# Attention scores as f32 products on 32-row tiles of masked q and k, interleaved with the products for the row maxima

## What was changed

The three bf16 parts, the scratch in HBM, the stacks and the split of the maxima are gone. The columns of q and k are laid out by `spread_weights` so that the 128 partitions of a group hold four heads of 32 rows, 16 of each of the two maps. `parts` copies q and k twice (`qm`, `km`), each time multiplied by a column that leaves one map's rows and makes the others zero; in `km` one of these rows is one, and in `qm` the DMA of the maxima fills it. A product is now f32 on one 32-row tile, with 128 weight columns and 256 moving columns. In the loop `scores_and_maxima` issues, for each of two maps, two products of scores on two tiles and two of maxima, of another batch, on the other two; both maxima banks and both score banks of the unit must be free before its first product. The orders of all engines are new, and in the feed-forward stage the second half of the last product is issued after a turn instead of ahead of it.

```diff
+def place(d, r):
+    return d % 2, 2 * (d // 2 % 2 == 0) + r
...
+FILLS = [("kv first", 0), ("kv second", 0), ("max 12", 2), ("max 13", 2), ("max 14", 2), ("max 15", 2), ("turn 1", 2),
+         ("q first", 0), ("q second", 0), ("max 0", 1), ("max 1", 1), ("max 2", 1), ("max 3", 1), ("max 4", 1),
+         ("max 5", 1), ("max 6", 1), ("max 7", 1), ("max 8", 1), ("max 9", 1), ("turn 0", 1), ("max 10", 1),
+         ("max 11", 1)]
...
-            spl = sb("spl", [P, 2, 3, NG * L], BF16)
-            rest = sb("rest", [P, 2, NG * L])
-            qst = sb("qst", [P, 2, NG * SLOTS, L], BF16)
-            kst = sb("kst", [P, 2, NG * SLOTS, L], BF16)
+            own = sb("own", [P, 2])
+            ownw = sb("own_wide", [P, 2 * HG])
+            unit = sb("unit", [P, 2])
+            qm = sb("qm", [P, 2, 2, NG, L])
+            km = sb("km", [P, 2, 2, NG, L])
             nm = sb("nm", [P, 2, NT, NG * SLOTS])
-            mrow = sb("mrow", [2 * SLOTS, NG, L], BF16)
-            nmh = sb("nmh", [P, NG, NT, 2, SLOTS], BF16)
+            mrow = sb("mrow", [SLOTS, NG, L])
...
-                    def write_parts(b):
...
-                    def load_stacks(b):
...
                     def max_row(b, g):
                         par = b[1] % 2
                         sp.wait_ge(S["row_copied"], at(b, 2, g + 1))
-                        sp.dma_start(qst[SROWS:KROWS, par, g:NG * SLOTS:NG, :], mrow[:, g, :]).then_inc(s_mrow[g][par], 16)
+                        for w in range(2):
+                            first = FH * (1 - w)
+                            sp.dma_start(qm[first:P:DH, par, w, g, :], mrow[w * HG:(w + 1) * HG, g, :]
+                                         ).then_inc(s_mrow[g][par], 16)
...
-                    def maximum(ring, b, j):
-                        n, _, _, before = ring.plan[f"max {j}", b[1]]
-                        free(ring, before)
+                    def rows(r):
+                        return slice(r * DH, (r + 1) * DH)
+                    def wait_for_maxima(ring, b, d):
+                        for j in (2 * d, 2 * d + 1):
+                            free(ring, ring.plan[f"max {j}", b[1]][-1])
+                        if d == 0:
+                            pe.wait_ge(S["parts_ready"], at(b, 4, 4))
+                    def maximum(ring, b, d, w):
                         par = b[1] % 2
-                        g, t, pair = j // 8, j // 4 % 2, j % 4
-                        if j % 8 == 0:
-                            pe.wait_ge(s_stack[g][par], atp(b, 32))
-                        for i in range(2):
-                            m = slot(g, pair * 2 + i)
-                            last = mm(rg[:, n % 2, i * L:(i + 1) * L], qst[0:SROWS, par, m, t * P:(t + 1) * P],
-                                      kst[0:SROWS, par, m, :])
-                        last.then_inc(S["ring_filled"], 1)
+                        for r in range(2):
+                            n = ring.plan[f"max {2 * d + r}", b[1]][0]
+                            t, tile = place(d, r)
+                            last = mm(rg[:, n % 2, w * L:(w + 1) * L], qm[rows(tile), par, w, d // 4, t * P:(t + 1) * P],
+                                      km[rows(tile), par, w, d // 4, :])
+                            if w == 1:
+                                last.then_inc(S["ring_filled"], 1)
+                    def maxima(ring, b, d):
+                        wait_for_maxima(ring, b, d)
+                        for w in range(2):
+                            maximum(ring, b, d, w)
                     def turn_row(ring, b, g):
                         n, _, _, before = ring.plan[f"turn {g}", b[1]]
                         free(ring, before)
-                        pe.wait_ge(S["max_split"], at(b, 2, g + 1))
+                        pe.wait_ge(S["ring_drained"], ring.drained(ring.plan[f"max {8 * g + 7}", b[1]][1]))
                         for t in range(NT):
-                            last = nc.tensor.transpose(rgh[0:2 * SLOTS, n % 2, t * P:(t + 1) * P],
-                                                       nmh[:, g, t].rearrange("p a s -> p (a s)"), identh[:])
+                            last = turn(rg[0:SLOTS, n % 2, t * P:(t + 1) * P], nm[:, b[1] % 2, t, g * SLOTS:(g + 1) * SLOTS])
                         last.then_inc(S["ring_filled"], 1)
...
-                    def scores(b, u):
...
+                    def wait_for_scores(b, u):
                         if u == 0 and first_of_all(b):
                             for copied in s_wc:
                                 pe.wait_ge(copied, len(turns) // 2)
                         if u % 4 == 0:
-                            pe.wait_ge(s_mrow[g][par], atp(b, 16))
+                            pe.wait_ge(s_mrow[u // 4][b[1] % 2], atp(b, 32))
+                        if b[0] is not None or 16 * b[1] + 2 * u > 0:
+                            pe.wait_ge(S["exp_done"], at(b, 16, 2 * u))
+                    def score(b, u, w):
+                        par = b[1] % 2
+                        g, i, kt = u // 4, u // 2 % 2, u % 2
                         for half in range(2):
-                            if b[0] is not None or 16 * b[1] + 2 * u + half - 1 > 0:
-                                pe.wait_ge(S["exp_done"], at(b, 16, 2 * u + half - 1))
-                            for j in range(2):
-                                m = slot(g, (2 * half + j) * 2 + i)
-                                last = mm(ex[:, half, j * L:(j + 1) * L],
-                                          kst[0:KROWS, par, m, kt * P:(kt + 1) * P],
-                                          qst[0:KROWS, par, m, :])
-                            last.then_inc(S["scores_done"], 1)
+                            tile = 2 * i + half
+                            last = mm(ex[:, half, w * L:(w + 1) * L], km[rows(tile), par, w, g, kt * P:(kt + 1) * P],
+                                      qm[rows(tile), par, w, g, :])
+                            if w == 1:
+                                last.then_inc(S["scores_done"], 1)
+                    def scores(b, u):
+                        wait_for_scores(b, u)
+                        for w in range(2):
+                            score(b, u, w)
+                    def scores_and_maxima(ring, b, u, c, d):
+                        wait_for_scores(b, u)
+                        wait_for_maxima(ring, c, d)
+                        for w in range(2):
+                            score(b, u, w)
+                            maximum(ring, c, d, w)
...
                     def tick(t, ring):
+                        b0, b1, b2, b3, b4, b5 = [back(t, age) for age in (0, 1, 2, 3, 4, 5)]
+                        sums(b3, 0)
+                        keys_values(ring, b0)
+                        pe.wait_ge(S["squared"], at(b4, 2, 2))
+                        turn_x2(b5, 0)
+                        pe.wait_ge(S["h2_ready"], at(b4, 1, 1))
                         turn_x1(b1, 1)
+                        scores_and_maxima(ring, b3, 6, b2, 6)
                         project_q(b1, 1)
+                        scores_and_maxima(ring, b3, 7, b2, 7)
+                        pe.wait_ge(S["x2T_copied"], at(b5, 1, 1))
                         project_k(b1, 0)
+                        turn_row(ring, b2, 1)
+                        sums(b3, 1)
+                        queries(ring, b0)
+                        pe.wait_ge(S["parts_ready"], at(b1, 4, 2))
+                        mixed(b0, 0, 1)
+                        scores_and_maxima(ring, b2, 0, b1, 0)
+                        sums(b3, 2)
+                        pe.wait_ge(S["parts_ready"], at(b1, 4, 4))
+                        mixed(b0, 1, 0)
                         sums(b3, 3)
+                        attend(b3, 4)
+                        attend(b3, 5)
+                        attend(b3, 6)
+                        attend(b3, 7)
+                        scores_and_maxima(ring, b2, 1, b1, 1)
+                        pe.wait_ge(S["y_ready"], at(b0, 2, 1))
+                        project_v(b1, 1)
+                        project_out(b0, 0)
+                        scores_and_maxima(ring, b2, 2, b1, 2)
                         attend(b2, 0)
+                        pe.wait_ge(S["h0_ready"], at(b0, 1, 1))
+                        turn_attended(b3, 0)
                         attend(b2, 1)
+                        scores_and_maxima(ring, b2, 3, b1, 3)
+                        pe.wait_ge(S["v_copied"], at(b1, 1, 1))
+                        project_wo(b3, 1)
+                        scores_and_maxima(ring, b2, 4, b1, 4)
                         attend(b2, 2)
+                        turn_row(ring, b1, 0)
+                        scores_and_maxima(ring, b2, 5, b1, 5)
                         attend(b2, 3)
...
-                    def high_part(b, side, bank):
+                    def parts(b, side, bank):
+                        if first_of_all(b) and side == 0:
+                            act.wait_ge(s_own, 4)
```

(262 more changed lines are left out.)

857 lines of the change are left out of this document (259 added, 598 removed), and 30 rows, old and new, of tables (FIRST_FILLS, LAST_FILLS).

## The program it belongs to

```python
def attn(x, Wq, Wk, Wv, norm_w, Wo, bo, diff_weight):    # x: 16 batches x 256 tokens x 256
    b, s, e = x.shape; H, F = 8, 16
    qs = (x @ Wq.T).reshape(b, s, H, 2, F)
    ks_ = (x @ Wk.T).reshape(b, s, H, 2, F)
    vs = (x @ Wv.T).reshape(b, s, H, 32)
    scores = jnp.einsum('bqhif,bkhif->ibhqk', qs, ks_) * F ** -0.5   # 2 maps x 8 heads, 256 x 256, contraction of 16
    atts = jax.nn.softmax(scores, axis=-1)
    o = jnp.einsum('bhqk,bkhe->bqhe', atts[0] - diff_weight * atts[1], vs)
    rms = rsqrt(mean(o * o, axis=(-2, -1)) + eps)
    return ((o * rms * norm_w).reshape(b, s, e) @ Wo.T + bo) * (1 - diff_weight)

def reference(x, ...):
    h = tok(x, ...)                        # token mixer with exponential weights, output product, norm
    h = h + attn(layernorm(h), ...)
    return h + ffn(layernorm(h), ...)      # 256 -> 704 -> 256 with fake-quantised activations and weights
```

## Where the time went without the edit

| | |
|---|---|
| device time, median of 3 runs | 678.94 us (675.82 to 678.99) |
| the profiled execution | 680.21 us, span 678.4 us |
| busy: TensorE (PE) / its weight loads (PEld) | 609.6 us (90%) / 371.7 us (55%) |
| busy: VectorE (DVE) / GpSimd (POOL) / ScalarE (ACT) | 539.1 us (79%) / 442.4 us (65%) / 390.0 us (57%) |
| DMA | 68.23 MB, mean 101 GB/s |

### Its profile

How to read it: one execution, slowest core, us unless ns; L and a number is a source line. 1 busy time by engine, 2 the same in 40 slices (tenths; PEclk the granted TensorE clock), 3 DMA queues, 4 the chain that set the end, 5 groups by cost and what they waited for, 6 DMA issues and landing times. The chain is left out here.

```text
span 678.4 us, 14381 instructions
## 1 busy us (share of the span) xinstructions
PE 609.6 (90%) x4549; PEld 371.7 (55%) x4549; DVE 539.1 (79%) x1003; ACT 390.0 (57%) x738; POOL 442.4 (65%) x540
## 2 busy tenths in 40 slices
PE   5276889999999999999999999999998996888896
PEld 3153656565767666666657676666654543222243
DVE  2867487887888797979888887979877745899885
ACT  1541346554655556555556555565546554998693
POOL 6225377786878878787968788787876682666100
PEclk9759699999999999999999999999999999999999
DMA  7407253635536272635355362726154300000024
GB/s 229 133 22 196 75 114 112 140 115 83 165 78 164 57 185 70 147 115 102 129 95 164 79 167 51 186 70 147 66 123 133 58 1 0 2 0 1 0 95 155
DMA packets 95479, 68.23 MB, mean 101 GB/s; under 512 B 5073, under 2 KB 95185, under 8 KB 95441
## 3 DMA queue, kind: packets, MB, share of 16 engines
q1 hardware_dynamic: 95440, 67.75, 38.5%
HBM read 38.11 MB, written 29.36 MB: 99 GB/s over the span
## 5 line engine op out<-in xcount | busy, mean ns | idle before, releaser
L1560 DVE TENSOR_REDUCE nm<-rg 128x2 f32<-128x512 f32 x256 | 165.1, 684 | 22.5 <-PE rg L502 20.6
L1198 ACT ACTIVATE pr<-ex 128x512 f32<-128x512 f32 x256 | 138.5, 593 | 71.9 <-PE ex L502 69.2
L1974 POOL TENSOR_TENSOR pair<-pr 128x1024 f32<-128x1024 f32 x64 | 151.1, 2360 | 7.6 <-ACT pr L1198 7.4
L502 PE MATMUL rg<-kst,qst 96*128 96x256 bf16 x512 | 92.7, 279 | 10.2 <-DVE nm L1560 6.7
L502 PE MATMUL ex<-qst,kst 98*128 98x256 bf16 x512 | 78.7, 273 | 1.1 <-ACT pr L1198 0.6
L502 PE MATMUL osum<-pr,vs 128*32 128x256 f32 x1024 | 75.3, 388 | 1.6 <-DVE tt L1588 1.6
L502 PEld LDWEIGHTS rg<-kst,qst 96*128 96x128 bf16 x512 | 37.8, 98 | 64.8 <-DVE nm L1560 42.4
L502 PE MATMUL gen<-ewt,ekv 128*128 128x256 f32 x256 | 63.2, 392 | 0.1
L502 PEld LDWEIGHTS ex<-qst,kst 98*128 98x128 bf16 x512 | 44.9, 97 | 25.0 <-issue 11.1
L1600 DVE RECIPROCAL yw<-yw 128x256 f32<-128x256 f32 x32 | 56.1, 1753 | 1.1
L1999 POOL TENSOR_TENSOR spl<-rest,spl 128x512 bf16<-128x512 f32 x32 | 37.1, 1159 | 29.2 <-ACT spl L1261 28.7
(11 more groups left out here) (165 smaller groups left out, 1250.3 us busy)
## 6 DMA issues: line engine op xcount, KB each, us to landing
split_scratch<-spl SPq DMA_DIRECT2D x32, 384.0 KB, 2.9
qst<-split_scratch SPq DMA_DIRECT2D x32, 384.0 KB, 5.8
kst<-split_scratch SPq DMA_DIRECT2D x32, 384.0 KB, 7.2
split_scratch<-spl SPq DMA_DIRECT2D x32, 256.0 KB, 2.7
xts<-in_xt SPq DMA_DIRECT2D x16, 256.0 KB, 2.8
xns<-in_xn SPq DMA_DIRECT2D x16, 256.0 KB, 3.1
split_scratch<-spl SPq DMA_DIRECT2D x32, 128.0 KB, 2.0
out_h<-x2t SPq DMA_DIRECT2D x7, 512.0 KB, 2.9
```

Of the source, the lines that this page charges most:

```text
L502: return nc.tensor.matmul(o, a, b, start=start, stop=stop)
L1198: nc.scalar.activation(pr[:, u % 4, 2 * half:2 * half + 2, :], ex[:, half, :], ACT.Exp, scale=float(FH) ** -0.5).then_inc(S["exp_done"], 1)
L1560: nc.vector.tensor_reduce(nm[:, b[1] % 2, j // 4 % 2, c:c + 2], rg[:, n % 2, :].rearrange("p (s k) -> p s k", s=2), AX.X, ALU.max, negate= ...
L1974: nc.gpsimd.tensor_tensor(ps2[:, m % 2], pr[:, 2 * m % 4], pr[:, 2 * m % 4 + 1], ALU.add).then_inc(S["pair_ready"], 1)
```

## Timing with the edit

Run time went up by 13.2%.

The kernel became slower: 767.88 us (763.82 to 770.7) against 678.94, ratio 1.132 with a 95% interval of 1.123 to 1.142. The profiled execution has a span of 761.7 us, 83.3 us more than before.

What follows compares the result with a forecast made beforehand. The prediction took TensorE to bound the loop, with VectorE just as full after the change. Ten loop batches near 27.5 us save 36 us and six at the ends about 10 more, giving 632 us, range 612 to 657.

Steps and rivals of the forecast that it cites:

- a second step, the length of a batch: In the loop, a batch was to fall from 31.16 us to near 27.5, giving 36 us over ten batches.
- TensorE bounds the kernel where the change acts: In the loop, TensorE was taken as the bound, busy 276.61 of 280 us from 200 to 480 us.
- What is removed, put at 10.6 us a batch: Per batch, 64 bf16 products go: 32 of maxima at 6.4 us with idle time, 32 of scores at 4.2 us.
- What is put in, 64 products at 0.07 us, 4.6 us a batch: Per batch, 64 f32 products on 32-row tiles cost about 4.6 us, if four tiles overlap as well as two.
- The six batches outside the loop, put at 10 us less: At the ends, scratch stores and loads and GpSimd splits leave the way to the first scores, saving about 10 us.
- A batch limited by VectorE at 27.5 us: In the loop, VectorE at 25.2 us is as full as TensorE and waits for each unit's fill, so near 27.5.
- The strongest way to a slower kernel, 764 us: Row tiles don't overlap, 64 products take 16 us against 10.6, 16 batches add about 85 us; slower by over 0.5%: 0.08.

## Review

### Why the prediction was wrong

**The main cause.** The forecast was 632 us, and 767.88 was measured. The change was to save time of TensorE, and it saved none. Its f32 products take 8.6 us of TensorE's time a batch where four share the array, against 8.2 for the bf16 ones that they replace, and twice as long where they share it by two, ahead of and behind the loop; the waits of the new orders come on top. With bf16 products on the same tiles, in the same order and with the same waits, the kernel took 684.53 us. So 83 of the 136 us between forecast and result go with the price of the f32 products. The other 52.5 go with a second step, the length of a batch.

**TensorE bounds the kernel where the change acts: right.** Before, it was busy 276.92 of 280.32 us over nine batches of the loop; afterwards 291.64 of 317.01. A unit of the loop is four products of scores and four of maxima, issued together on four tiles. Putting the maxima on the tiles that the scores use made it 0.86 us longer and the kernel 838.69 us.

**What is removed, put at 10.6 us a batch: too much.** The busy time of the group of maxima holds the ends of matmuls that overlap the next ones, and of the 10.2 us of idle time counted with it only 1.6 fell between 250 and 480 us. Summed from each start to the start of the next work, the 64 bf16 products took 8.2 us a batch.

**What is put in, 64 products at 0.07 us, 4.6 us a batch: this step failed.** The price was read from 16 records of the profile that took 1.16 us, as if they were 16 products. They were eight; an f32 product is two records. They also had 128 moving columns and shared the array by two, where the new ones have 256 and share it by four; that these two differences cancel is luck. In the loop eight units of 1.07 us make 8.6 us a batch, no less than the 8.2 that went. TensorE's busy time for a batch rose from 30.8 to 32.4 us instead of falling to 25. Only 0.4 us of this rise are the products themselves; 1.2 us are spread over its other products and turns, and why these became longer was not tested.

A product on 32 rows is no shorter than one on 128: four records on four tiles start every 0.215 us, and eight records on the full array take 1.83 us up to the start of the next work, 0.23 each. The Trainium skill says the same in "TensorE: Matmul & The Clock Gate", section "Why this matters for your kernels": one matmul of K=32 takes as long as one of K=128, and the gain is that tiles run side by side; the trace agrees. It says in "FP8 and Floating Point Precision", section "TensorE Precision Notes", that true FP32 is four passes through the array. The trace agrees roughly: a unit of f32 products is four groups of four records, 0.215 us apart, 0.86 us in all; in bf16 it is two groups, 0.12 us apart, 0.24 us, which makes 3.6 times. So in the loop the four tiles only pay back the f32 price, and nothing is left as a gain.

**The six batches outside the loop, put at 10 us less: wrong, some 44 us more.** Head and tail became 48 us longer, with the loop's tenth batch in them. The same price was used as if four tiles were always side by side. Outside the loop 72 units of scores or of maxima stand without a partner on the other two tiles, and at a granted clock of 1.00 most take 0.96 to 1.07 us for half of a loop unit's work. By an estimate from these times that is about 35 us more than if they were paired (72 at some 1.02 us against 36 at 1.07). With half of the products of these units left out, the kernel took 736.43 us, the head 10.9 and the tail 16.7 us less. What makes up the other 9 us was not found. Leaving out the scratch in HBM, 50 of the 68 MB moved, showed no gain of its own: head and tail of the kernel with bf16 products, which does without it too, were within 0.6 us of before. That the new waits hide a gain there is not excluded.

**A batch limited by VectorE at 27.5 us: also wrong, and apart from the price.** VectorE's busy time came as forecast, 25.4 us a batch for 25.2, but it did not set the batch. With bf16 products, which took 2.6 us a batch and so less than the forecast price, TensorE was busy 26.8 us, near the forecast 25; a batch still took 31.5, and the kernel was 52 us above the forecast. The waits were foreseen, but about 4.8 us of idle time on TensorE a batch was not counted, and VectorE was not full either, at 226.8 of 283.8 us. When VectorE's reductions of the maxima also took half of the keys, a batch still took 31.03 us and the kernel 676.76; other waits in the engines' fixed orders took over. Which change of order would free it was not tried.

**The waits in the changed loop itself.** TensorE's idle time rose by 2.4 us a batch, more than half of the 4.1 us that a batch grew. With f32 products and these reductions at 0.418 us for 0.685, a batch got 0.87 us shorter and the kernel took 748.65 us. So the waits for the banks that the reductions empty are a smaller part of the loss, 19 us where the cheaper products gave 83; the two overlap, and their shares don't add up. The rest of the idle time stays open.

**The strongest way to a slower kernel, 764 us: the time came by luck, the mechanism did not.** It said that tiles would not overlap. They did, fully. Its price had the same slip: the eight records of 1.99 us were four products, 0.5 us each, so that 64 without overlap would be an estimated 32 us a batch and not 16.

### What to carry to other kernels

Before pricing a product from records of the profile, count the products in the code, and compare their columns and tiles: an f32 product here was two records and took some 3.6 times as long as a bf16 one on the same tiles. In f32 four tiles of 32 rows in flight took as much of TensorE as the bf16 products that they replaced, and two tiles twice as much. So give every unit a partner on the other tiles, at the ends of the pipeline too; being neighbours in the queue was enough here. In this kernel, which TensorE bounds, taking away 50 MB of transfers and work of other engines bought nothing that the runs show. And a saving on one engine is not yet a saving of time: with products cheaper than forecast, the waits of the new order kept the batch at 31.5 us.

### What was not expected of the hardware

The order of issue within a unit did not matter: with eight records of scores issued ahead of eight of maxima on other tiles, the first maxima started 0.03 us after the first scores, ahead of scores issued before them, and the kernel took 769.15 us for 767.88. The Trainium skill says in "TensorE: Matmul & The Clock Gate", section "The mechanism", that matmuls start and end in program order; the starts in this trace differ from it across row tiles.

In one execution of the kernel with the shorter reductions TensorE had a granted clock of 0.76 from 60 to 130 us, against 0.88 in the changed kernel, and batch 5 came at 207.56 us for 204.25. That the shorter reductions cause it is not shown: the four executions of that kernel had mean granted clocks of 0.974, 0.972, 0.965 and 0.959 and took 744.83, 746.68, 750.62 and 753.81 us, and the low clock was seen in the last. That the clock alone held the head back was not tested.
